# Graph attention: the mask of 223 of the 512 score units is subtracted on VectorE instead of added on TensorE

## The edit

In 223 units, chosen by a small model of VectorE's load when the list is made (at most 2 in any 4 neighbours in a row, 3 in the last chunk), TensorE stops after the low matmul. VectorE then subtracts a key-major mask from the scores in PSUM and writes them to `Pr` in SBUF, which frees the PSUM buffer, and ScalarE takes the exponential in place in `Pr`. The key-major mask of the unit is made by ScalarE, in place, from a 128x512 int32 piece of the transposed adjacency `adjT`, which the DMA queue reads again for each such unit into one of three buffers. The query-major adjacency is read in pieces of 128x512 (two buffers) instead of 128x1024, with one ScalarE instruction for each piece. Some small buffers are packed together to make room. In the other 289 units the work is as before.

```diff
+    PN = N // CW
+    PIECES = PN * CT
...
-    def to_mask_act(self, nc, act, n, masks, half):
-
-        q = n % self.QN
-        t, w = q // 4, q % 4
-        act.wait_ge(self.adj_in[n % self.KEPT], 16 * (self.QN // self.AS + (n - self.QN) // self.KEPT + 1))
-        nc.scalar.activation(masks[:, t, w * self.QW:(w + 1) * self.QW], self.A[:, n % self.KEPT], ACT.Relu, bias=half,
-                             scale=-BIG).then_inc(self.converted, 1)
+    def read_rows(self, sp, adj, c, i, tile, done):
+
+        t, w = i // self.PN, i % self.PN
+        sp.dma_start(tile, adj[(c * CT + t) * P:(c * CT + t + 1) * P, w * CW:(w + 1) * CW]).then_inc(done, 16)
+
+    def rows_to_mask(self, nc, act, i, tile, masks, half):
+
+        t, w = i // self.PN, i % self.PN
+        nc.scalar.activation(masks[:, t, w * CW:(w + 1) * CW], tile, ACT.Relu, bias=half, scale=-BIG).then_inc(self.converted, 1)
...
+        more = k.sb(ctx, "ga_cols", [P, CW], I32)
...
+        row_slots = [gm.A[:, 0, 0:CW], gm.A[:, 0, CW:QW]]
+        col_slots = [gm.A[:, 1, 0:CW], gm.A[:, 1, CW:QW], more[:]]
+        row_in, col_in = gm.adj_in[0:2], [*gm.adj_in[2:4], k.sem("ga_col_in")]
+        RS, TS = len(row_slots), len(col_slots)
+        ROWS_BASE, COLS_BASE = [QN // gm.AS] * RS, [QN // gm.AS] * 2 + [0]
+
+        def rows_ready(c, q):
+
+            return q + 1 if c == 0 else QN + (c - 1) * gm.PIECES + 2 * (q + 1)
...
-                        at += [(ahead + 0.01, "convert", c, q), (start, "score_max", c, (range(H), q))]
+                        at += [(ahead + 0.01, "convert", c, 2 * q), (ahead + 0.02, "convert", c, 2 * q + 1), (start, "score_max", c, (range(H), q))]
...
+                free, taken, cuts = 0.0, [], []
+                for p in at:
+                    now, what, c, i = p
+                    if what in BUSY:
+                        free = max(free, now) + BUSY[what]
+                    elif what == "scores":
+                        last = taken[-3:]
+                        fits = free <= now + 1.0 and sum(last) < (2 if c < NC - 1 else 3)
+                        taken.append(fits)
+                        if fits:
+                            free = max(free, now + 0.35) + BUSY_CUT
+                            cuts.append((now, c, i))
+                for n, (now, c, i) in enumerate(cuts):
+                    at += [(now - 1.6, "cut_mask", c, n), (now + 0.3, "cut", c, (i, n))]
+                    at += [(cuts[n - TS][0] + 0.31 if n >= TS else -90, "read_cols", c, (i, n))]
+                reads = [p for p in at if p[1] == "convert"]
+                for n, p in enumerate(reads):
+                    at += [(reads[n - RS][0] + 0.001 if n >= RS else -91, "read_rows", p[2], (p[3], n))]
+                cut_at = {(c, i): n for n, (_, c, i) in enumerate(cuts)}
+                return [p[1:] for p in sorted(at, key=lambda p: p[0])], cut_at
+
+            BUSY = {"max": 1.06, "row": 0.6, "output": 0.8, "sums_out": 0.6, "add_output": 0.7, "stats": 0.7}
+            BUSY_CUT = 0.58
+            plan, cut_at = schedule()
...
-                    for n in range(QN, NC * QN):
-                        gm.read_adj(sp, a["adj"], n)
+                    for what, c, i in plan:
+                        if what == "read_rows":
+                            piece, n = i
+                            if n >= RS:
+                                sp.wait_ge(converted, QN + n + 1 - RS)
+                            gm.read_rows(sp, a["adj"], c, piece, row_slots[n % RS], row_in[n % RS])
+                        elif what == "read_cols":
+                            u, n = i
+                            if n >= TS:
+                                sp.wait_ge(cut, n + 1 - TS)
+                            sp.dma_start(col_slots[n % TS], a["adjT"][c, :, u % NT]).then_inc(col_in[n % TS], 16)
...
+                    def cut_off(c, u, i):
+
+                        n = c * U + u
+                        dve.wait_ge(trans, n + 1)
+                        dve.wait_ge(cut_made, i + 1)
+                        if n >= PSL:
+                            dve.wait_ge(used, n + 1 - PSL)
+                        dve.tensor_tensor(Pr[:, n % PSL], pt[:, n % 2], col_slots[i % TS].bitcast(BF16)[:, 0:CW], ALU.subtract).then_inc(cut, 1)
...
-                            act.wait_ge(trans, n + 1)
-                            if n >= PSL:
-                                act.wait_ge(used, n + 1 - PSL)
-                            nc.scalar.activation(Pr[:, n % PSL], pt[:, n % 2], ACT.Exp).then_inc(probs, 1)
+                            if (c, i) in cut_at:
+                                act.wait_ge(cut, cut_at[c, i] + 1)
+                                nc.scalar.activation(Pr[:, n % PSL], Pr[:, n % PSL], ACT.Exp).then_inc(probs, 1)
+                            else:
+                                act.wait_ge(trans, n + 1)
+                                if n >= PSL:
+                                    act.wait_ge(used, n + 1 - PSL)
+                                nc.scalar.activation(Pr[:, n % PSL], pt[:, n % 2], ACT.Exp).then_inc(probs, 1)
+                        elif what == "cut_mask":
+                            if i == 0:
+                                act.wait_ge(filled, FILLED)
+                            act.wait_ge(col_in[i % TS], 16 * (COLS_BASE[i % TS] + i // TS + 1))
+                            nc.scalar.activation(col_slots[i % TS].bitcast(BF16)[:, 0:CW], col_slots[i % TS], ACT.Relu, bias=half,
+                                                 scale=-BIG).then_inc(cut_made, 1)
                         elif what == "convert" and c >= 1:
-                            if (c, i) == (1, 0):
+                            n = (c - 1) * gm.PIECES + i
+                            if n == 0:
                                 act.wait_ge(filled, FILLED)
                             if c >= 2:
                                 act.wait_ge(trans, (c - 1) * U)
-                            gm.to_mask_act(nc, act, c * QN + i, NM[c % 2], half[:])
+                            act.wait_ge(row_in[n % RS], 16 * (ROWS_BASE[n % RS] + n // RS + 1))
+                            gm.rows_to_mask(nc, act, i, row_slots[n % RS], NM[c % 2], half)
...
-                            pe.wait_ge(probs, n - 1)
+                            before = divmod(n - 2, U)
+                            if before in cut_at:
+                                pe.wait_ge(cut, cut_at[before] + 1)
+                            else:
+                                pe.wait_ge(probs, n - 1)
                         if j == 0:
                             pe.wait_ge(reduced, ring["row", c, h] + 1)
-                            pe.wait_ge(converted, (c + 1) * QN)
+                            pe.wait_ge(converted, rows_ready(c, QN - 1))
                         queries = slice(c * CW, (c + 1) * CW)
                         nc.tensor.matmul(pt[:, n % 2], kA[:, h, j * P:(j + 1) * P], qA[:, h, queries],
                                          start=True, stop=False, skip_group_check=True)
-                        nc.tensor.matmul(pt[:, n % 2], kB[0:KB, h, j * P:(j + 1) * P], qB[0:KB, h, queries],
-                                         start=False, stop=False, skip_group_check=True)
-                        for t in range(CT):
+                        mm = nc.tensor.matmul(pt[:, n % 2], kB[0:KB, h, j * P:(j + 1) * P], qB[0:KB, h, queries],
+                                              start=False, stop=(c, u) in cut_at, skip_group_check=True)
+                        for t in range(CT if (c, u) not in cut_at else 0):
                             mm = nc.tensor.matmul(pt[:, n % 2, t * P:(t + 1) * P], NM[c % 2][:, t, j * P:(j + 1) * P],
                                                   minus[:], start=False, stop=(t == CT - 1), skip_group_check=True)
                         mm.then_inc(trans, 1)
```

More of the change, by code:

```diff
@@ L80, in __init__ @@
         self.identb = self.sb(ctx, "identb", [P, P], BF16)
-        self.ones = self.sb(ctx, "ones", [P, P], F32)
     def sb(self, ctx, name, shape, dt):
@@ L175, in stage_start @@
         g.stage_first(k, ctx)
+        ones = k.sb(ctx, "ones", [P, P], F32)
         in2T = k.sb(ctx, "in2T", [P, N], F32)
@@ L222, in _ @@
                 pool.dma_start(edge[:], a["bucket_edges"].rearrange("(o n) -> o n", o=1).broadcast_to([P, BUCKETS])).then_inc(late, 16)
-                pool.memset(k.ones[:], 1.0).then_inc(made, 1)
+                pool.memset(ones[:], 1.0).then_inc(made, 1)
                 for m in (k.ident, k.identb):
@@ L258, in sum_up @@
                         pe.wait_ge(y_done, t + 1)
-                        mm = nc.tensor.matmul(pS[:], k.ones[:], g.V[:, t, :], start=(t == 0), stop=(t == NT - 1))
+                        mm = nc.tensor.matmul(pS[:], ones[:], g.V[:, t, :], start=(t == 0), stop=(t == NT - 1))
                     return mm
@@ L668, in read_adj @@
         t, w = q // 4, q % 4
[L669 to L672, removed]
+        slot = n % self.AS
+        if n >= self.AS:
```

(41 more changed lines are left out.)

## What the kernel has to compute

```python
q = (x @ Wq).reshape(N, HEADS, DH)
k = (x @ Wk).reshape(N, HEADS, DH)
v = (x @ Wv).reshape(N, HEADS, DV)
scores = jnp.einsum('nhd,mhd->hnm', q * SCALE, k)
scores = jnp.where(adj[None, :, :] > 0, scores, NEG_INF)
attn = jax.nn.softmax(scores, axis=-1)
sat = jnp.einsum('hnm,mhd->nhd', attn, v).reshape(N, V_DIM)
out = jnp.concatenate([sat[:SIZE_U] @ weightr, sat[SIZE_U:] @ weightd], axis=0)
```

## The kernel as it stood

| what | value |
|---|---|
| median of 3 runs | 1765.35 us (1762.79 to 1888.61) |
| the profiled execution, its own time | 1764.28 us |
| span of its slowest core | 1762.5 us (cores: 1754.0 to 1762.5) |
| mean granted clock of TensorE, share of full | 0.956 to 0.960 on all cores |
| busy over the span: TensorE matmul, VectorE, ScalarE, GpSimd | 91%, 68%, 54%, 62% |
| HBM read over the span | 141.86 MB |

### One profiled run, no edit

The page is one execution under the profiler, slowest core; times in us unless marked ns, Lnnn a source line. Parts: engine busy times, 40 slices in busy tenths (PEclk is TensorE's granted clock), DMA queues, the critical chain, the costliest instruction groups (busy, mean ns, idle before and its releaser), DMA issues. The chain is left out here.

```text
span 1762.5 us, 35320 instructions; the slowest of 8 cores (1754.0 to 1762.5 us)
## 1 busy us (share of the span) xinstructions
PE 1598.5 (91%) x13796; PEld 1029.4 (58%) x13796; DVE 1196.8 (68%) x2453; ACT 957.8 (54%) x1537; POOL 1086.5 (62%) x987
## 2 busy tenths in 40 slices
PE   6799999988979899999999999999988799999882
PEld 6699999986444544454545454445545366666651
DVE  4799999866788566556555556564115788888864
ACT  3355555645857455656566656565536254444441
POOL 0588788843420366777777777777863366666660
PEclk9899999988989899999999999999999799999995
DMA  8877666301320123323232323231004100000000
GB/s 252 256 212 212 196 205 204 95 20 54 97 66 25 37 76 117 108 84 103 81 106 85 108 84 109 79 107 46 1 8 115 26 1 1 1 1 1 2 1 11
DMA packets 49773, 149.58 MB, mean 85 GB/s; under 512 B 9877, under 2 KB 14037, under 8 KB 49350
## 3 DMA queue, kind: packets, MB, share of 16 engines
q1 hardware_dynamic: 48934, 145.72, 27.1%
q0 software_dynamic: 672, 1.61, 0.4%
HBM read 141.86 MB, written 0.26 MB: 81 GB/s over the span
## 5 line engine op out<-in xcount | busy, mean ns | idle before, releaser
L1178 POOL TENSOR_TENSOR ga_probs_lo<-ga_probs 128x512 f16<-128x512 f32 x512 | 528.8, 1055 | 245.1 <-ACT ga_probs L1311 244.6
L1311 ACT ACTIVATE ga_probs<-ga_pt 128x512 f32<-128x512 f32 x512 | 306.0, 598 | 291.3 <-PE ga_pt L1412 278.8
L1189 DVE CUSTOM_DVE_ANT_0 ga_junk<-ga_pm,ga_nm 128x1024 bf16<-128x1024 f32 x256 | 313.1, 1223 | 217.5 <-PE ga_pm L1371 175.6
L420 POOL TENSOR_TENSOR gat_logits<-gat_logits,gat_nm 128x512 f32<-128x512 f32 x192 | 261.8, 1386 | 110.8 <-DVE gat_logits L469 110.3
L1715 POOL TENSOR_TENSOR sa_probs_lo<-sa_probs 128x1024 f16<-128x1024 f32 (+2 forms) x192 | 216.7, 1142 | 125.0 <-ACT sa_probs L1841 124.5
L560 PE MATMUL gat_po<-gat_V,gat_probs 128*128 128x129 f32 x2048 | 263.6, 280 | 0.0
L1841 ACT ACTIVATE sa_probs<-sa_pt 128x1024 f32<-128x1024 f32 (+15 forms) x256 | 159.7, 625 | 177.8 <-PE sa_pt L1786 176.3
L560 PEld LDWEIGHTS gat_po<-gat_V,gat_probs 128*128 128x128 f32 x2048 | 248.0, 193 | 4.4 <-ACT gat_probs L521 1.3
L1412 PEld LDWEIGHTS ga_pt<-ga_minus,ga_nm 128*128 128x128 bf16 x2048 | 158.2, 97 | 124.0 <-issue 1.9
L1424 PE MATMUL ga_poA<-ga_probs,ga_V 128*128 128x512 bf16 x512 | 199.4, 390 | 0.2
L1412 PE MATMUL ga_pt<-ga_minus,ga_nm 128*128 128x128 bf16 x2048 | 198.7, 219 | 0.0
(11 more groups left out here) (368 smaller groups left out, 2758.0 us busy)
## 6 DMA issues: line engine op xcount, KB each, us to landing
gat_adj<-in_adjT SPq DMA_DIRECT2D x128, 512.0 KB, 5.1
ga_adj<-in_adj SPq DMA_DIRECT2D x128, 512.0 KB, 3.7
in2T<-in_inlayer2T SPq DMA_DIRECT2D x2, 1024.0 KB, 11.4
sa_KS<-sa_khi SPq DMA_DIRECT2D x16, 128.0 KB
sa_QS<-sa_qhi POOLq DMA_DIRECT2D x8, 128.0 KB, 3.6
sa_KS<-sa_klo SPq DMA_DIRECT2D x8, 128.0 KB
sa_causA<-in_causal_rows SPq DMA_DIRECT2D x1, 512.0 KB
sa_QS<-sa_qlo POOLq DMA_DIRECT2D x4, 128.0 KB, 3.9
```

What stands on the lines that cost most here:

```text
L420: pool.tensor_tensor(L[:, u % LS], L[:, u % LS], NM[:, c % 2, j], ALU.add).then_inc(masked, 1)
L1178: pool.tensor_tensor(Pl[:, n % PSL], Pr[:, n % PSL], high(n), ALU.subtract).then_inc(lows, 1)
L1189: dve.tensor_tensor_reduce(junk[:], pm[:, i % 2], NM[c % 2][:, q // 4, keys], 1.0, -2 * BIG, ALU.subtract, ALU.max, mx[:, c % 2, h, q // 4 ...
L1311: nc.scalar.activation(Pr[:, n % PSL], pt[:, n % 2], ACT.Exp).then_inc(probs, 1)
```

## Timing with the edit

New time over old: 1.0607, so slower.

The kernel became slower: 1868.49 us (median of 5 runs) against 1765.35 us, ratio 1.0607 with a 95% interval of 1.0588 to 1.0626. In some executions the cores of one die show a lower granted clock and take longer: two of the five runs before were such, and the ratio leaves them out, and in the profiled execution after the change (1880.39 us) cores 4 to 7 had a mean clock of 0.923 to 0.926 and up to 1878.6 us, cores 0 to 3 one of 0.938 to 0.940 and 1855.5 to 1859.7 us.

A forecast was written before the change was run, and what follows sets the result against it. The prediction took TensorE to bound the unit loop, busy 99.97 of every 100 us. Savings of 49 us less 16 us of waits and last-chunk loss made 33 us, hence 1732 us, range 1716 to 1757.

The forecast's parts named there:

- gains 0.22 us for each cut: In cut units of the unit loop TensorE drops four mask matmuls, giving back at most 223 x 0.22 = 49 us.
- ScalarE's added work: On ScalarE, 223 key-major masks at about 0.60 us and 112 pieces turned into pairs: some 141 us.
- pieces in two halves: On ScalarE, 112 adjacency pieces become pairs, 2 x 0.60 us for 1.14.
- VectorE's subtraction: In each cut unit about 0.65 us, taking VectorE from 57 us to about 76 in 94.
- The reads "stay hidden": Added DMA reads of 58 MB double 96 GB/s at a DMA share of 0.30 and cost no time.
- the estimate of the waits: Cuts behind maxima and exponentials behind them in the fixed list: about 0.06 us per cut, 13 us (an estimate).
- The rival of the forecast: Waits behind maxima and new masks take back two thirds of the gain, leaving 1749 us; within 2% had 0.44.
- cuts behind maxima: On VectorE, a cut behind a 1.22 us maximum frees its PSUM buffer late, and exponentials behind it slip.
- The last chunk: With up to three units in four cut, ScalarE sets the pace; a third of the 10 us, 3 us, is lost.
- TensorE's clock: In the unit loop TensorE was taken at full clock; no loss from a lower clock entered the sum.

## Looking back

### Why the prediction was wrong

The forecast was 1732 us with a range of 1716 to 1757, faster or unchanged; measured were 1868.5 us, 6% slower. The main cause of the outcome is that the work went into two in-order lists, ScalarE's and VectorE's, that had hardly any margin: before, a third of the exponentials ended only 0.31 to 0.35 us before TensorE put new scores into their buffer, one of only two. ScalarE must now take masks, landings and the exponentials behind subtractions in turn, and TensorE stops for each one that is late: on core 3 for 98.5 us of the loop (chunks 1 to 7, 709 us), 41 of them for exponentials of units that keep their mask matmuls, 34 for subtractions, 21 for ScalarE's copies of the output sums. With the key-major masks made only once and the adjacency in its old pieces, the kernel took 1779.4 us; the small pieces added 34 us, one 0.71 us mask instruction for each cut 31 us, and the reads with their waits 24 us. These 89 of 103 us (82 of 96.5 in the loop) are the price of making key-major masks and of the room they take. The other 14 us, 15 in the loop, are 58 us of waits and lower clock that the cuts alone bring, less the 43 that TensorE saved. No engine was full: ScalarE was busy for 69 of 100 us.

- TensorE bounds the loop at 99.97 of 100 us and gains 0.22 us for each cut: right, but the forecast took 223 cuts, 49 us. The trace has 199 cuts (2048 mask matmuls became 1252), 43 us.
- ScalarE's added work was put at 141 us, with 0.60 us for a mask of 512 columns, as for an exponential of that size, and pieces in two halves nearly free. A mask took 0.713 us and a half piece 0.711 us against 1.142 us for a whole: 199 x 0.713 + 112 x 0.28 = 173 us, and an exponential from SBUF took 0.626 us in place of 0.598. The two durations of one instruction at 512 and 1024 columns give a fixed part of 0.28 us that the halving pays twice. This agrees with the Trainium skill, "ScalarE: Activation LUTs", section "Rules for kernel authors": about 0.3 us for each instruction with a bias from a tile, and 0.83 ns for each element, which gives an estimate of 0.72 us.
- VectorE's subtraction was put at 0.65 us and took 0.69 us. That term was right to 0.04 us.
- The reads "stay hidden": wrong, though the DMA share rose only to 0.49. A read of 256 KB landed 3.1 us after its issue (median), one of 512 KB 3.7 us before, so half the bytes took most of the time. With three buffers for columns, issued only when a cut had freed one, ScalarE waited for landings of key-major pieces for 28 us on core 7 over the span, up to 3.06 us at once, and for those of query-major pieces for 25 us. Without the reads the kernel was 24 us faster. Half-size row pieces, refilled in pairs, cost 11 us alone and 34 us beside cuts; the forecast gave them no wait.
- The step that failed most is the estimate of the waits, "about 0.06 us for each cut", 13 us in all, for which no row was given. In the loop TensorE saved 43 us and the loop grew by 96.5, so waits and the lower clock cost 140 us, 0.70 us for each cut. On core 3 that is 98.5 us of idle TensorE and 41 us of slower matmuls; the clock of 0.95 over 709 us accounts for about 35 of these (an estimate). The forecast read the engines' load (81 of 94 us for ScalarE) and took what was left for slack. But the slack of this loop is the two score buffers: before, an exponential of a plain unit began 0.07 us after its scores (mean), after 1.07 us, and up to 4.8 us. The rival of the forecast, waits that eat two thirds of the gain (1749 us), named the mechanism and was far too small. So the mechanism was foreseen and its size was not.
- The forecast named cuts behind maxima as the first source of waits. Shortening the maxima from 1.22 to 0.29 us, with masks made once and pieces of 1024 columns, took 29.5 us out of the loop: real, and half of the 58 us that the cuts alone bring. The last chunk has no maxima. It was to gain 7 us and took 81.9 us against 77.5; without the mask instructions it took 72.3 us. There the mask instruction, at 0.71 us beside a 0.63 us exponential in three units of four, is what costs, and the reads do not (81.2 us without them).
- TensorE's clock was put at nothing. It was full for the whole loop before; after the change it is 0.95 of full over the loop on core 3. On core 7 it fell to 0.50 after two stops of 1.43 and 1.53 us.

What stays open: of the 58 us about 29 are left with short maxima. On core 3 TensorE is then still idle for 18 us of the loop's 602, 10.5 of them in 12 waits for a subtraction. The longer way of a cut unit, 0.69 us of subtraction and a hand-over ahead of its exponential, fits (cut units still begin their exponential 1.01 us after the scores, plain ones 0.30 us), but no run separates it from the lists' order. The shares of masks, reads and pieces hold for the order in which they were added; in another order they would differ.

### What to carry to other kernels

When a loop is bound by one engine that others feed through two buffers and fixed lists, what counts for work moved to them is how late it makes the thing the bound engine waits for, not whether their busy time still fits. Before moving anything, measure how long a buffer is free before the bound engine takes it again: 0.31 to 0.35 us in a third of the units here, against 0.69 us for the subtraction and 0.71 us for a mask, which were put in front of it. And price halves of an instruction from two sizes of it, not in proportion.

### What the runs showed of the hardware

ScalarE's int32 to bf16 instruction took 0.711 us for 128x512 and 1.142 us for 128x1024: 0.28 us do not depend on the size. The same engine's exponential of 128x512 took 0.587 to 0.598 us from PSUM and 0.626 us from SBUF, in place. TensorE's granted clock fell to its lower level (0.50 of full) after two stops of 1.43 and 1.53 us, and matmuls of 512 columns then started 0.40 to 0.43 us apart in place of 0.22; VectorE at 64 of 100 us, up from 57, did not slow GpSimd's instruction (1058 ns after, 1060 before). VectorE's instructions on 4 columns at the end of a head's maxima took 0.17 us or, of the same line in the same trace, 0.71 to 0.97 us; why is not shown.
